# A hybrid layer on 8 cores: C's rows fetched two states ahead, the first chunk's convolution diagonals kept on chip, five cast buffers in place of three

**Profiler page.** The page is one execution under the profiler, slowest core; times in us unless marked ns, Lnnn a source line. Parts: engine busy times, 40 slices in busy tenths (PEclk is TensorE's granted clock), DMA queues, the critical chain, the costliest instruction groups (busy, mean ns, idle before and its releaser), DMA issues.

```text
span 4233.1 us, 61417 instructions; the slowest of 8 cores (4108.1 to 4233.1 us)
## 1 busy us (share of the span) xinstructions
PE 3384.2 (80%) x11141; PEld 1416.2 (33%) x11141; DVE 3696.8 (87%) x3766; ACT 2528.9 (60%) x4900; POOL 3584.5 (85%) x1620
## 2 busy tenths in 40 slices
PE   1558877888889789878888888897898788887667
PEld 1223322333334333333333333333333333332223
DVE  3139989989899999989989899999999899999994
ACT  2337655567556666567655675566765776554542
POOL 4159889989898888989889898988999898899993
PEclk9779999999999999999999999998999999999999
DMA  7576866666777777776777787775776677788773
GB/s 223 143 245 159 205 177 174 185 188 179 189 189 195 172 196 192 195 202 158 207 186 185 186 180 205 179 197 169 203 216 172 203 167 212 183 194 194 155 178 103
DMA packets 326488, 787.35 MB, mean 186 GB/s; under 512 B 36896, under 2 KB 56608, under 8 KB 319136
## 3 DMA queue, kind: packets, MB, share of 16 engines
q1 hardware_dynamic: 324960, 783.16, 71.3%
q10 hardware_dynamic: 1152, 0.26, 0.0%
HBM read 732.43 MB, written 50.86 MB: 185 GB/s over the span
## 4 chain that ended last, share of the span: by engine, by line
PE 27%; DMA 19%; issue 16%; DVE 15%; POOL 13%; ACT 7%; SPq 2%; DVEq 1%; ACTq 0%; POOLq 0%
PE ps_y L796 12%; DMA s_ring<-bcr 11%; DVE s_ring L1135 9%; POOL s_ring L995 8%; POOL s_ring L987 4%; DMA s_winz<-win_t 3%; ACT ps_dec L929 3%; DVE s_ring L1124 3%; DMA y<-s_x 2%; PE ps_a L788 2%; PE ps_b L748 1%; PE ps_b L788 1%; PE ps_a L758 1%; PE ps_b L758 1%; PE ps_a L748 1%
## 5 line engine op out<-in xcount | busy, mean ns | idle before, releaser
L995 POOL TENSOR_TENSOR s_ring<-s_ring 128x1024 f32<-128x1024 f32 x1024 | 2430.4, 2388 | 385.8 <-DMA s_ring<-bcr 241.9
L796 PE MATMUL ps_y<-s_ring,s_ident 128*128 128x512 f32 x4096 | 2049.6, 630 | 470.2 <-POOL s_ring L995 446.2
L1135 DVE TENSOR_TENSOR_SCAN s_ring<-ps_dec,s_Hcar,s_ring 128x512 f32<-128x512 f32 x1792 | 2216.6, 1267 | 45.0 <-POOL s_ring L995 27.5
L929 ACT ACTIVATE ps_dec<-s_dt,s_Aneg 128x512 f32<-128x512 f32 x2048 | 1394.8, 686 | 805.6 <-DVE s_ring L1135 800.7
L796 PEld LDWEIGHTS ps_y<-s_ring,s_ident 128*128 128x128 f32 x4096 | 766.8, 198 | 1386.2 <-issue 1339.9
L987 POOL TENSOR_TENSOR s_ring<-s_ring 128x1024 f32<-128x1024 f32 x448 | 1057.5, 2361 | 8.4 <-DMA s_ring<-bcr 8.3
L1124 DVE TENSOR_TENSOR s_ring<-ps_v,s_ring 128x1024 f32<-128x1024 f32 x512 | 612.3, 1196 | 7.6 <-DMA s_ring<-bcr 7.5
L1135 DVE TENSOR_TENSOR_SCAN s_ring<-ps_dec,s_ring 128x512 f32<-128x512 f32 x256 | 301.1, 1206 | 10.5 <-POOL s_ring L995 5.0
L788 PE MATMUL ps_b<-s_xm,s_winz 128*128 128x512 bf16 x528 | 146.2, 427 | 91.4 <-DMA s_winz<-win_t 62.1
L788 PE MATMUL ps_a<-s_xm,s_winz 128*128 128x512 bf16 x496 | 139.9, 433 | 64.9 <-DMA s_winz<-win_t 26.2
L1113 DVE TENSOR_TENSOR s_ring<-s_ring 128x1024 f32<-128x1024 f32 x64 | 165.4, 2585 | 25.8 <-DMA s_ring<-bcr 25.8
(11 more groups left out here) (192 smaller groups left out, 2913.0 us busy)
## 6 DMA issues: line engine op xcount, KB each, us to landing
s_ring<-bcr SPq DMA_DIRECT2D x512, 512.0 KB, 5.6
s_ring<-bcr SPq DMA_DIRECT2D x1024, 256.0 KB, 6.4
s_w<-wlin_t SPq DMA_DIRECT2D x48, 1024.0 KB, 7.9
s_winz<-win_t SPq DMA_DIRECT2D x128, 256.0 KB, 6.8
s_winx<-win_t SPq DMA_DIRECT2D x112, 256.0 KB, 5.3
s_x<-x SPq DMA_DIRECT2D x32, 512.0 KB, 5.0
s_ring<-Win SPq DMA_DIRECT2D x8, 2048.0 KB, 18.5
park<-s_x SPq DMA_DIRECT2D x32, 512.0 KB, 5.1
```

The costliest lines, as they stand in the source:

```text
L796: last = pe.matmul(tile(ps_y, jj), s_ident[:, :], Z(step_no(c, p, n))[:, jj, :], start=False, stop=(n == NST - 1), skip_group_check=True)
L929: act.activation(DEC(*st), tile(s_dt[p % 2], jj), AF.Exp, scale=s_Aneg[:, a:a + 1]).then_inc(sem[k], 1)
L995: pool.tensor_tensor(Z(s), H(s), both(CB(s)), ALU.mult).then_inc(sem[k], 1)
L1135: v.tensor_tensor_scan(H(s)[:, jj, :], DEC(*("e", c, p, n, jj)), U(s, jj), s_Hcar[:, a:a + 1] if c else 0.0, ALU.mult, ALU.add).then_inc(s ...
```

**Old kernel.**

| | before |
|---|---|
| time, median of three runs | 4206.01 us (4199.56 to 4214.78) |
| profiled execution: time / span of its slowest core | 4234.69 / 4233.1 us |
| spans of the 8 cores | 4108.1 to 4233.1 us |
| mean granted TensorE clock of the cores | 0.943 to 0.951 |
| busy: VectorE, GpSimd, TensorE, ScalarE | 3696.8, 3584.5, 3384.2, 2528.9 us |
| first B product of the scan on GpSimd starts at | 280.47 us |
| GpSimd's product with a row of C | 2388 ns, x1024 |
| fetch of a C row (256 KB), issue to landing | 6.4 us, x1024 |

**Task.**

```python
x = x + _L0_attn_a_ref(_layernorm(x), B_w, C_w, log_A, D_param)
x = x + _L0_ffn_ref(_layernorm(x), ffn_weight)
x = x + _L0_attn_b_ref(_layernorm(x), W_in, conv_w, conv_b, W_x, W_dt, b_dt, A_log, D_param, W_out)
x = x + _L0_ffn_ref(_layernorm(x), ffn_weight)

# _L0_attn_b_ref
xz = x @ W_in
x_branch, z_branch = jnp.split(xz, 2, axis=-1)
xc = jnp.pad(x_branch.transpose(0, 2, 1), ((0, 0), (0, 0), (D_CONV - 1, 0)))
xc = lax.conv_general_dilated(xc, conv_w, (1,), 'VALID', feature_group_count=D_INNER)   # D_CONV = 4
x_conv = jax.nn.silu((xc + conv_b[None, :, None]).transpose(0, 2, 1))
x_dbl = x_conv @ W_x                       # -> dt_low (64), Bm (16), Cm (16)
dt = jax.nn.sigmoid(dt_low @ W_dt + b_dt) * (DT_MAX - DT_MIN) + DT_MIN
def step(h, inp):                          # over time, 2048 channels x 16 states
    dt_t, B_t, C_t, x_t = inp
    dA = jnp.exp(dt_t[:, :, None] * A[None])
    h = dA * h + (dt_t * x_t)[:, :, None] * B_t[:, None, :]
    y_t = jnp.sum(h * C_t[:, None, :], axis=-1)
    return (h, y_t)
y = (ys + x_conv * D_param) * jax.nn.silu(z_branch)
return y @ W_out
```

**Modification.** Three things. (1) `bC` of step i + 2, not i + 1, stands in SyncE's queue at step i; C has four buffers as before, so it waits there for the product of step i - 2 in place of i - 3. (2) The diagonals are made in six groups (`dia`) on GpSimd, behind the first norm and between the first three casts, in homes that are idle in the prologue (the weight tiles `s_wx` and `s_wz`, and `s_dt`); the first chunk's convolution reads them there, with no fetch, and their store to DRAM serves the later chunks. VectorE's matrices of D (`da`) are made behind the first norm too. (3) The casts rotate over five buffers in place of three; the two new ones lie in `s_x`, the home of the residual, from when the first chunk's residual is parked. Rounds 3 and 4 are placed behind the third norm, 5 to 7 within the projection, 8 to 11 closer together; the load of round 2 stands at the start, and the next load is queued ahead of a round's store.

```diff
 NORM_WAIT = 5
+CASTS = (0, 1, 2, 3, 4, 0, 1, 2, 4, 0, 1, 2)
+DIAGS = 6
+DIAG = [(j // 2, j % 2) if j < 8 else (j // 4 + 2, j % 4) for j in range(16)]
...
     te = place_norm(plan, c, "A", [plan.put(s, ("xi", c, b)) + 4 for b, s in enumerate(at)])
+    if c == 0:
+        plan.put(te[-2], ("da",))
+        for i in range(DIAGS):
+            if i % 2 == 0:
+                place_round(plan, i // 2, te[-2])
+            plan.put(te[-2], ("dia", i))
+            plan.put(te[-1] + 12, ("dgs", i))
...
     fr = place_ffn(plan, c, "B", place_norm(plan, c, "B", ra))
     for b in range(NB):
         plan.put(fr[b] + 1, ("pk", c, b))
-    return place_norm(plan, c, "C", fr)
+    te = place_norm(plan, c, "C", fr)
+    if c == 0:
+        for i in (3, 4):
+            place_round(plan, i, te[-1] + 1)
+    return te
...
-        plan.put(cv[-2] + 1, ("dg", c, j))
+            plan.put(cv[-2] + 1, ("dg", c, j))
...
         if c == 0 and j in (3, 7, 11):
-            place_round(plan, 3 + j // 4, ix[-1] + 1)
+            place_round(plan, 5 + j // 4, ix[-1] + 1)
             if j == 11:
-                for i in range(6, 12):
-                    place_round(plan, i, ix[-1] + 1 + 4 * (i - 5))
+                for i in range(8, 12):
+                    place_round(plan, i, ix[-1] + 1 + 3 * (i - 7))
...
     plan.put(t, ("wc", i))
-    plan.put(t + 2, ("ws", i))
     if i + 3 < 12:
         plan.put(t + 2, ("wl", i + 3))
+    plan.put(t + 2, ("ws", i))
 
 
 def place_weights(plan):
 
-    plan.put(1, ("wf", 0), ("wf", 1), ("wl", 0), ("wl", 1))
+    plan.put(1, ("wf", 0), ("wf", 1), ("wl", 0), ("wl", 1), ("wl", 2))
     plan.put(6, ("cbt",), ("cbx",))
-    plan.put(10, ("dgs", 0), ("dgs", 1), ("wl", 2))
-    for i in range(3):
-        place_round(plan, i, 20 + 2 * i)
...
     yield ("bC",) + steps[0]
+    yield ("bC",) + steps[1]
...
-        if i + 1 < len(steps):
-            yield ("bC",) + steps[i + 1]
+        if i + 2 < len(steps):
+            yield ("bC",) + steps[i + 2]
...
-    diag_of = lambda i: s_ring[:, 8192 + 2048 * i:8192 + 2048 * (i + 1)].bitcast(BF16)
+    diags_of = lambda i: (s_wx[0][:, :], s_wx[1][:, :], s_wz[0][:, :], s_wz[1][:, :], s_dt[0][:, :].bitcast(BF16), s_dt[1][:, :].bitcast(BF16))[i]
+    diag_of = lambda j: diags_of(DIAG[j][0])[:, 512 * DIAG[j][1]:512 * (DIAG[j][1] + 1)]
     ffn_of = lambda h: s_xc[:, 4096 * h:4096 * (h + 1)]
-    cast_no = lambda i: i % 3 if i < 4 else 1 + i % 2
-    cast_of = lambda i: s_xm[1][:, :] if cast_no(i) == 2 else s_yg[:, 4096 * cast_no(i):4096 * (cast_no(i) + 1)]
+    cast_of = lambda i: (s_yg[:, 0:4096], s_yg[:, 4096:8192], s_xm[1][:, :], s_x[:, 0:2048].bitcast(BF16), s_x[:, 2048:4096].bitcast(BF16))[CASTS[i]]
     stage_dt = s_ring[0:DTR, 12288:12288 + DI]
+    s_less = s_ring[:, 12288:14336].bitcast(BF16)
...
+                        if c == 1:
+                            sp.wait_ge(*after("ix", 0, NJ - 1))
+                            sp.wait_ge(*after("ws", 3))
+                            sp.wait_ge(*after("ws", 8))
...
                             sp.wait_ge(*after("ws", j // 4))
+                            if j < 2:
+                                sp.wait_ge(*after("cv", 0, 7))
+                                sp.wait_ge(*after("dgs", j))
...
                             sp.wait_ge(*after("ws", 4 + p // 2))
+                            if p == 0:
+                                sp.wait_ge(*after("cv", 0, 7))
+                                sp.wait_ge(*after("dgs", 2 + jj))
...
-                        if c == 0:
-                            sp.wait_ge(*after("dgs", j // 8))
+                        if c == 1 and j < 2:
+                            sp.wait_ge(*after("dgs", DIAGS - 2))
+                            sp.wait_ge(*after("dgs", DIAGS - 1))
                         sp.dma_start(out=s_dg[j % 2][:, :], in_=d_diag[j]).then_inc(done_on, 16)
...
                     elif k == "dgs":
                         i = st[1]
-                        sp.wait_ge(dgb, (32, 64)[i])
-                        sp.dma_start(out=d_diag[8 * i:8 * (i + 1)].rearrange("j p m -> p j m"), in_=blocks(diag_of(i), 8)).then_inc(done_on, 16)
+                        js = [j for j in range(NJ) if DIAG[j][0] == i]
+                        sp.wait_ge(*after("dia", i))
+                        sp.dma_start(out=d_diag[js[0]:js[-1] + 1].rearrange("j p m -> p j m"), in_=blocks(diags_of(i), len(js))).then_inc(done_on, 16)
...
-                            sp.wait_ge(*after("dgs", 0))
-                            sp.wait_ge(*after("dgs", 1))
...
-                        pe.wait_ge(*after("dg", c, j))
+                        pe.wait_ge(*(after("dg", c, j) if c else after("dia", DIAG[j][0])))
                         pe.wait_ge(*after("hl", c, j))
                         pe.wait_ge(*after("xb", c, j))
                         pe.wait_ge(*after("cbx"))
                         pe.matmul(ps[:, :], s_cb3[:, :], s_pick[:, j:j + 1].broadcast_to([96, TC]), start=True, stop=False)
+                        dg = s_dg[j % 2] if c else diag_of(j)
                         for i in range(4):
-                            last = pe.matmul(ps[:, :], s_dg[j % 2][:, 128 * i:128 * (i + 1)], s_xbs[j % 2][:, i:TC + i], start=False, stop=(i == 3))
+                            last = pe.matmul(ps[:, :], dg[:, 128 * i:128 * (i + 1)], s_xbs[j % 2][:, i:TC + i], start=False, stop=(i == 3))
...
+                        elif jj == 0:
+                            act.wait_ge(*after("cv", 0, NJ - 1))
+                            act.wait_ge(*after("dgs", 4 + p))
...
-                pool.wait_ge(ready, 8)
-                for j in range(NJ):
-                    for i in range(4):
-                        pool.tensor_single_scalar(diag_of(j // 8)[:, 512 * (j % 8) + 128 * i:512 * (j % 8) + 128 * (i + 1)], s_ident[:, :],
-                                                  s_cw[:, 4 * j + i:4 * j + i + 1], ALU.mult).then_inc(dgb, 1)
                 for st in seq:
                     k = st[0]
-                    if k == "wc":
+                    if k == "dia":
+                        pool.wait_ge(ready, 8)
+                        pool.wait_ge(cast, 3)
+                        for j in range(NJ):
+                            if DIAG[j][0] == st[1]:
+                                for i in range(4):
+                                    last = pool.tensor_single_scalar(diag_of(j)[:, 128 * i:128 * (i + 1)], s_ident[:, :], s_cw[:, 4 * j + i:4 * j + i + 1], ALU.mult)
+                        last.then_inc(sem[k], 1)
+                    elif k == "wc":
                         i = st[1]
                         pool.wait_ge(*after("wl", i))
-                        if i >= 3:
-                            pool.wait_ge(*after("ws", i - 3 if i < 6 else i - 2))
-                            if i < 6:
-                                pool.wait_ge(*after("ix", 0, 4 * (i - 3) + 3))
-                        elif i == 2:
-                            pool.wait_ge(*after("tern"))
+                        held = [h for h in range(i) if CASTS[h] == CASTS[i]]
+                        if held:
+                            pool.wait_ge(*after("ws", held[-1]))
+                            if held[-1] < 4:
+                                pool.wait_ge(*after("ix", 0, 4 * held[-1] + 3))
+                        elif CASTS[i] > 2:
+                            for b in range(NB):
+                                pool.wait_ge(*after("app", 0, "C", b))
+                                pool.wait_ge(*after("pk", 0, b))
...
-                for j in range(KD):
-                    d = v.tensor_single_scalar(s_xc[:, 8192 + 128 * j:8192 + 128 * (j + 1)], s_ident[:, :], s_Da[:, j:j + 1], ALU.mult)
-                d.then_inc(tiny, 1)
-                rest = s_xc[:, 8192:9216]
-                v.wait_ge(tiny, 1)
-                v.tensor_copy(s_da3[:, 0:DM], rest).then_inc(ready, 1)
-                v.wait_ge(ready, 10)
-                v.tensor_sub(rest, rest, s_da3[:, 0:DM]).then_inc(ready, 1)
-                v.wait_ge(ready, 11)
-                v.tensor_copy(s_da3[:, DM:2 * DM], rest).then_inc(ready, 1)
-                v.wait_ge(ready, 12)
-                v.tensor_sub(rest, rest, s_da3[:, DM:2 * DM]).then_inc(ready, 1)
-                v.wait_ge(ready, 13)
-                v.tensor_copy(s_da3[:, 2 * DM:3 * DM], rest).then_inc(ready, 1)
...
-                    if k == "tsum":
+                    if k == "da":
+                        rest = s_xc[:, 8192:9216]
+                        for j in range(KD):
+                            d = v.tensor_single_scalar(rest[:, 128 * j:128 * (j + 1)], s_ident[:, :], s_Da[:, j:j + 1], ALU.mult)
+                        d.then_inc(thirds, 1)
+                        v.wait_ge(thirds, 1)
+                        v.tensor_copy(s_da3[:, 0:DM], rest).then_inc(thirds, 1)
+                        for q in range(2):
+                            v.wait_ge(thirds, 2 + 2 * q)
```

(25 more changed lines are left out.)

**Outcome.** Run time went down by 3.9%.

The changed kernel takes 4041.92 us (median of three runs, 4036.16 to 4042.69) where the kernel before took 4206.01: 0.9606 of the time, 95% interval 0.9581 to 0.9631, or 164 us less. That is the forecast direction, but beyond the range, whose low end was 4050 us.

The account below looks back on a forecast made before the run. The prediction took a chain of dependent steps to bound the prologue and VectorE's idle 7% to cap the scan's gain. It took 45 us (prologue) and 50 us (scan) from 4206 us, giving 4111 us, range 4050 to 4170 us.

Parts of the forecast that it names:

- Most of GpSimd's 237 us of waiting for rows of C goes, 170 us.: Scan: fetching C's rows one step earlier gives up to 3.8 us more against a 2.0 us mean wait, saving 170 us.
- GpSimd isn't the busiest engine, so I pass on a fourth to a third of what it wins, 50 us.: Scan: GpSimd's gain turns partly into longer waits for the scan, so 50 us come off the time.
- The cap of 265 us: Scan: VectorE's idle 7% bounds what may be won to some 265 us over 3700.
- The prologue gives 45 us.: Prologue, up to the first scan step: 72 us leave the chain, of which 45 us are kept.
- Making the diagonals later: Prologue: diagonals move between first and second norm, on the GpSimd the second norm needs; perhaps 15 of 30 us kept.
- The reloads of the diagonals from DRAM: Prologue, convolution: three waits of 41.9 us go, but twelve rounds of weights set the end; 30 of 42 us kept.
- One step nearer, SyncE's stop may delay all behind it.: Scan, SyncE's queue: stopping at step i - 2's product delays B rows and weight tiles, 0.1 us per step; 4293 us.

**Why the prediction missed: direction right, the scan's share more than twice as large.**

The main cause of the measured 164 us is the second state of lead for C's rows: the fetch of a row is queued two scan steps ahead and no longer one. Alone it took the kernel before to 0.9723 of its time, 117 us less; the new prologue alone gave 49 us (0.9883). The sum is the whole change. The prediction had them as 50 and 45 us. (In a scan step VectorE scans the states, from products with a row of B, and GpSimd multiplies them with a row of C; both kinds of rows are fetched through SyncE's one queue.)

**"Most of GpSimd's 237 us of waiting for rows of C goes, 170 us."** Right in kind and too small: with the lead alone 226.6 us went, all but 10.8 on the slowest core. At the prediction's own rate (50 of 170 passed on) that makes 67 us in place of 50; the other 50 of the 117 us are the next step's. What made the rows late is partly shown: SyncE's queue serves its stages in order, and at every second step C's row stood behind B's fetch, with its wait for an earlier product and its 512 KB. With C's fetch ahead of B's and the lead unchanged, the wait fell from 84 to 237 us to 48 to 75 us on the cores, but B's rows came late instead, and the kernel gained only some 36 to 47 us. The Trainium skill ("DMA: Bandwidth & Descriptors", section "Queues, rings and completion order") says that each DMA engine consumes a queue's descriptors in ring order; the landing of a row of C 6.4 us after its issue, and 5.0 us with the two fetches exchanged, agrees with it. Where the rest of the wait comes from is not shown. Other stages of that queue are likely: in the kernel before one stop of it is seen, from 2123.14 to 2133.72 us, ended by a weight tile's fetch (`s_winx`), with a fetch of B (line 635) and then one of C (line 641) behind it (start, us):

```profile
2123.14 0.32 SPq L641 DMA_DIRECT2D s_ring<-bcr  x1
2133.72 0.32 SPq L600 DMA_DIRECT2D s_winx<-win_t  x1
2134.19 0.32 SPq L635 DMA_DIRECT2D s_ring<-bcr  x1
2134.60 0.38 SPq L641 DMA_DIRECT2D s_ring<-bcr  x1
```

GpSimd's product at 2144.74 us then began after 6.47 us of waiting for a row.

**"GpSimd isn't the busiest engine, so I pass on a fourth to a third of what it wins, 50 us."** This is the step that failed. On the slowest cores GpSimd's wait for C fell by 226.6 us (237.4 to 10.8, with the lead alone), its wait for VectorE's scan rose by 105.8 us (104.7 to 210.5), and the scan with what follows became 127.6 us shorter (3952.6 to 3825.0): 56% passed on, not 25 to 33%. By the times of several runs, 117 us of 226.6, it is 52%. TensorE's granted clock from 400 to 3900 us was 0.96 in the kernel before and with the lead alone, so the clock has no part in it. Two things were overlooked.

First, the share was argued from GpSimd's rank (VectorE is the busier one), and VectorE's own waits were not added up. VectorE idled 243.7 of 3500 us, and only 29.7 of that named GpSimd's product with a row of C. About half of what shrank were waits on TensorE and ScalarE: TensorE adds the products up in the same in-order stream as its projections, so a late product delays the projections behind it. VectorE's waits of the kernel before, 400 to 3900 us:

```profile
DVE s_yg L1151 <- PE ps_y L796: 40.9, 37, 3.4
DVE s_zg L1140 <- ACT s_zg L942: 39.1, 34, 3.9
DVE s_xc L1098 <- ACT s_xc L886: 38.7, 22, 3.4
DVE s_ring L1135 <- POOL s_ring L995: 29.7, 32, 2.2
```

and of the kernel after:

```profile
DVE s_xc L1130 <- ACT s_xc L910: 20.8, 10, 3.2
DVE s_yg L1183 <- PE ps_y L820: 17.1, 22, 1.6
...
DVE s_zg L1172 <- ACT s_zg L969: 12.3, 12, 3.5
```

These three rows fell from 118.7 to 50.2 us, and the one that names GpSimd from 29.7 to 2.6; VectorE's idle time fell from 243.7 to 110.5 of 3500 us (busy 3256.34 and 3389.53). With the lead alone the three were 51.6 us, the one that names GpSimd 1.9, and VectorE's idle time 126.5 us; TensorE's wait for GpSimd's product fell from 354.1 to 259.8 us, and ScalarE's waits for TensorE's results ahead of `s_zg` and `s_xc`, for which VectorE waits in turn, from 177.7 to 112.3. The Trainium skill ("TensorE: Matmul & The Clock Gate", section "The mechanism" of the part on packing small matmuls) calls the matmuls a strict FIFO; that TensorE's wait for the product and VectorE's waits on TensorE and ScalarE fell together agrees with it. That a late product reaches VectorE by this road is read from the rows, and no run isolates it.

Second, the metric is the slowest core, and the waits were not alike on the cores. In the kernel before, the two cores that waited 84 and 102 us for C needed 3829 us from their first product with a row of B to their end, about what the changed kernel needs everywhere (3799 to 3823); the one that waited 237 us needed 3953. So the share isn't constant: 19 of 84 us came back on the first of these cores (23%, near the forecast) and 130 of 237 on the last (55%), and the last is the one that counts. How far the cores lie apart changes from run to run: in six more runs of the kernel before they were 37 to 120 us apart, and the time stayed at 4200 to 4219 us, which suggests that some core waited at the high level each time; those runs have no trace. The cap of 265 us that the prediction set from VectorE's idle 7% was sound.

**"The prologue gives 45 us."** The time says 49 us, with an interval of 37 to 62, so the sum came out near. The traces say more: the first product with a row of B, with which the scan begins, came 62.9 us earlier on the slowest cores and 61.9 in the mean. In two kernels that left the prologue as before that mean start was 272 us and not 278, so some 6 us of it may be the run's. That the sum is near is partly luck, as its terms were mis-sized and one was missing. Making the diagonals later was to give 15 us of 30: the first projection started 11.4 us earlier (148.7 to 137.3), because the second norm now waits for the diagonals as feared. GpSimd also stood idle 9.76 us for the first load of weights, whose cast is placed ahead of the diagonals (start us, us; idle before in brackets):

```profile
40.73 3.60 POOL L1005 CAST s_yg<-s_ring 128x4096 bf16<-128x4096 f32 x1 [9.76 <-DMA s_ring<-Win]
...
69.94 31.13 POOL L986 TENSOR_SCALAR s_dt<-s_ident,s_cw 128x128 bf16<-128x128 f32 x32
101.04 1.37 POOL L1009 TENSOR_TENSOR s_stB<-s_stB,s_konst 128x2 f32<-128x2 f32 x2
```

The reloads of the diagonals from DRAM were to give 30 us of 42, on the ground that the twelve rounds of weights (load, cast, store), of unchanged bytes, set the end. With the reloads put back into the changed kernel, the first product with a row of B came 43.8 us later in the mean, and 47.0 us later on the slowest core, with 52.6 us of waits for them on its chain: little was covered. In the kernel before the rounds weren't held by their bytes: from 150 to 200 us the DMA engines were busy 44% of the time at 108 GB/s, as the casts waited for buffers that the projection, itself held by the reloads, had not yet read. Without reloads they ran at 245 GB/s with three cast buffers and at 313 with five; with reloads and five, at 237. In the changed kernel the bytes do bear on the end: its last two casts wait 6.4 and 6.5 us for their loads. And the two more cast buffers, for which the sum had no term, are worth 18.5 us: with three, the first product with a row of B came that much later. The three effects (11.4, 43.8 and 18.5 us) add up to 73.7 us against 61.9 us in the mean over the cores, so some of them is counted twice; how much was not measured.

**"One step nearer, SyncE's stop may delay all behind it."** It hardly did. SyncE now stands 1202.8 us at the product of GpSimd for a row of C (258.3 before) and 661.1 us for VectorE's product with a row of B (1112.4 before), from 400 to 3900 us, but the waits of VectorE and GpSimd for B's rows together stayed about as they were: 25.8 us before, 29.2 after. With the lead alone they were 45.5 us, so the stop has a small price. For the most part it only moved within the step.

**What to carry to other kernels.**

Before estimating what a wait passes on, add up the idle time of the busiest engine and ask of each row whether it lies behind the wait through another engine's in-order stream; the row that names the waiting engine directly (29.7 of 243.7 us here) is only part. Look at the wait on every core: when the metric is the slowest core and the wait is unevenly spread, what counts is that core's wait, not the average. And before "the bytes stay the same" is taken as the bound of a stretch, look at its DMA share: at 0.44, as here, the loads wait for something else, and removing that paid nearly in full (47.0 of 52.6 us on the slowest core).

**What the runs showed of the hardware.**

The landing time of the same 256 KB fetch of a row of C depends on when it is issued: 6.4 us (median) queued one step ahead, and 4.4 us queued two steps ahead with nothing else changed; with C's fetch ahead of B's, one step ahead, it is 5.0 us. One step ahead, the even steps issue it right behind the 512 KB of B; two ahead, it waits longer for a product of its own (1202.8 us in all in the changed kernel, 258.3 before), which sets it apart from them. The same fetches took 5.2 us on cores 6 and 7 of the kernel before and 5.9 to 6.5 on the others; with the new prologue alone they took 5.5 and 5.6 us on cores 4 and 5 and 6.1 to 6.7 on the others. It is a pair of neighbouring cores each time; why that pair is better off isn't settled.

TensorE's granted clock from 150 to 200 us was 1.00 (2.4 GHz throughout) in the changed kernel, where it was busy 49.01 of 50 us, 0.80 in the kernel before, where it was busy 30.24 us, and 0.71 with the reloads put back into the changed kernel, where it was busy 20.28 us, the last two behind waits for diagonals. So a fetch in front of the convolution cost twice: the wait, and slower matmuls behind it (in the kernel before, four of the convolution took 1.71 us at 181.41 us, after such a wait, and 0.87 us at 155.65, without one).
